# Adding the old state to the output products on VectorE instead of TensorE and ScalarE

## The edit

TensorE's thirteenth product of each output tile, identity times old state, goes, and so does ScalarE's copy of the result from PSUM. VectorE now adds the PSUM bank to the old state in place in `lds`, at the step at which ScalarE made its copy (two behind the step of the product), after that step's scan. The wait for the loaded chunk of the state moves from TensorE to VectorE, and the bank is freed by VectorE.

```diff
-            def product(t, e, ksteps, lhs, rhs, plus=None):
+            def product(t, e, ksteps, lhs, rhs):
                 k, uses = t.bank(*e)
                 pe.wait_ge(mm_free[k], FREE + uses)
                 for n in range(ksteps):
-                    ins = pe.matmul(mm_ps[:, k, 0:TOK], lhs(n), rhs(n), start=(n == 0), stop=(not plus and n == ksteps - 1))
-                if plus:
-                    ins = pe.matmul(mm_ps[:, k, 0:TOK], ident, plus(), start=False, stop=True)
+                    ins = pe.matmul(mm_ps[:, k, 0:TOK], lhs(n), rhs(n), start=(n == 0), stop=(n == ksteps - 1))
                 ins.then_inc(mm_done, 1)
...
-                    def state_before():
-                        c = i // JC
-                        if i % JC == 0:
-                            pe.wait_ge(s_full[c % 2], ((s - 1) * (CHUNKS // 2) + c // 2 + 1) * 16)
-                        return chunk4(lds[:, c % 2, :])[:, :, i % JC, :]
-                    product(t, e, KI, lambda n: w[:, n * P:(n + 1) * P], lambda n: us[:, hf, n * TOK:(n + 1) * TOK], state_before)
+                    product(t, e, KI, lambda n: w[:, n * P:(n + 1) * P], lambda n: us[:, hf, n * TOK:(n + 1) * TOK])
...
-            def copy_out(t, n):
-
-                for j in on(n - COPY_LAG, BACK_STEP):
-                    c, k = j // JC, t.bank("out", j)[0]
-                    act.wait_ge(mm_done, t.made("out", j))
-                    act.activation(chunk4(lds[:, c % 2, :])[:, :, j % JC, :],
-                                   mm_ps[:, k, 0:TOK].rearrange("p (g n) -> p g n", g=HG), ACT.Copy).then_inc(mm_free[k], 1)
...
-                    if t.back is not None:
-                        copy_out(t, n)
...
             def back_step(t, s, h, n):
                 if n == YHAT_STEP:
                     modes(s, h, GROUPS - 1)
+                for j in on(n - COPY_LAG, BACK_STEP):
+                    c, k = j // JC, t.bank("out", j)[0]
+                    if j % JC == 0:
+                        dve.wait_ge(s_full[c % 2], (s * (CHUNKS // 2) + c // 2 + 1) * 16)
+                    dve.wait_ge(mm_done, t.made("out", j))
+                    v = chunk4(lds[:, c % 2, :])[:, :, j % JC, :]
+                    dve.tensor_tensor(v, v, mm_ps[:, k, 0:TOK].rearrange("p (g n) -> p g n", g=HG), ALU.add
+                                      ).then_inc(mm_free[k], 1)
```

## What the kernel has to compute

```python
xp = gn(x).reshape(B, C, 3, H // 3, 3, W // 3).mean(axis=(3, 5))   # 9 tokens per image
h = layernorm(xp_tokens @ pe_w + pe_b)                             # 2048 -> 768
xs, z = split(h @ in_w)                                            # 768 -> 2 x 1536
xc = silu(depthwise_conv3(xs) + conv_b)
delta, Bp, Cp = from(xc @ xproj_w)                                 # delta by softplus
s = exp(delta * A) * s + delta * Bp * xc                           # 9 tokens, 16 states a channel
y = (sum over the states of s * Cp + xc * D) * silu(z)
x = x + resize(y @ out_w, to 24 x 12)                              # 1536 -> 2048
```

## Baseline

| | |
|---|---|
| median of 3 runs | 4439.25 us (4436.82 to 4441.06) |
| profiled execution | 4446.52 us, span 4444.8 us |
| granted TensorE clock, mean | 0.806 |
| busy TensorE / VectorE / ScalarE / GpSimd | 3111.0 / 3348.8 / 1574.4 / 1915.9 us |
| slots of the layers | about 970 to 3700 us |
| ScalarE copies of output products (L1078) | 52.1 us busy (407 ns each); idle before them 469.5 us, 469.3 until TensorE's L901 |
| VectorE scans (L1295) | 980.8 us busy (2554 ns each); idle before them 234.9 us, 110.2 until ScalarE's dA |

### Its profile

How to read it: one execution, slowest core, us unless ns; L and a number is a source line. 1 busy time by engine, 2 the same in 40 slices (tenths; PEclk the granted TensorE clock), 3 DMA queues, 4 the chain that set the end, 5 groups by cost and what they waited for, 6 DMA issues and landing times. The chain is left out here.

```text
span 4444.8 us, 41912 instructions
## 1 busy us (share of the span) xinstructions
PE 3111.0 (70%) x12866; PEld 2258.6 (51%) x12866; DVE 3348.8 (75%) x3164; ACT 1574.4 (35%) x2921; POOL 1915.9 (43%) x1134
## 2 busy tenths in 40 slices
PE   7767765664868869879869779769759167555564
PEld 5545554443646647657647557547637144223232
DVE  6999999249886886886886886886887924565564
ACT  5545543045444345444344444444434400000000
POOL 0000000028686676677677677677667830000000
PEclk9888887776989989989889889879879577555555
DMA  7455452443568568468469469458547337999999
GB/s 305 181 237 214 184 242 121 129 140 89 137 189 225 134 179 229 130 192 231 125 180 242 128 180 245 128 170 239 132 141 207 85 103 286 423 423 423 423 423 397
DMA packets 246093, 954.51 MB, mean 215 GB/s; under 512 B 15552, under 2 KB 85696, under 8 KB 237712
## 3 DMA queue, kind: packets, MB, share of 16 engines
q1 hardware_dynamic: 175264, 649.95, 40.0%
q0 software_dynamic: 36848, 151.38, 17.0%
q10 hardware_dynamic: 33792, 151.00, 8.2%
HBM read 635.83 MB, written 184.32 MB: 185 GB/s over the span
## 5 line engine op out<-in xcount | busy, mean ns | idle before, releaser
L1295 DVE TENSOR_TENSOR_SCAN st<-dA,work_ps 128x1152 f32<-128x1152 f32 x384 | 980.8, 2554 | 234.9 <-ACT dA L1095 110.2
L899 PE MATMUL mm_ps<-us,wring 128*128 128x288 f32 x3072 | 784.9, 413 | 331.8 <-DVE us L296 322.2
L818 POOL TENSOR_TENSOR st<-st,bc 128x1152 f32<-128x1152 f32 x288 | 784.2, 2723 | 360.5 <-DVE st L1295 360.5
L1095 ACT ACTIVATE dA<-xr,neg_a 128x256 f32<-128x256 f32 x1536 | 652.6, 500 | 665.6 <-DVE st L1295 617.5
L899 PEld LDWEIGHTS mm_ps<-us,wring 128*128 128x128 f32 x3072 | 592.6, 194 | 506.1 <-DVE us L296 226.7
L899 PE MATMUL mm_ps<-hid,wring 128*128 128x288 f32 x2304 | 631.0, 437 | 140.0 <-DVE us L1247 63.4
L401 PE MATMUL sums<-xb,st_con 128*128 128x288 f32 x2048 | 531.9, 425 | 207.8 <-DMA xb<-x_dram 207.8
L899 PEld LDWEIGHTS mm_ps<-hid,wring 128*128 128x128 f32 x2304 | 474.2, 207 | 294.5 <-issue 124.4
L401 PEld LDWEIGHTS sums<-xb,st_con 128*128 128x128 f32 x2048 | 407.9, 200 | 331.4 <-issue 214.1
L1486 DVE TENSOR_TENSOR xa<-xa,acc 128x1152 f32<-128x1152 f32 x256 | 336.6, 1351 | 273.0 <-DMA xa<-x_dram 258.8
L1440 PE MATMUL acc<-ap_spread,turned 9*128 9x288 f32 x2048 | 323.5, 737 | 299.7 <-DVE xa L1486 275.8
(11 more groups left out here) (164 smaller groups left out, 3971.7 us busy)
## 6 DMA issues: line engine op xcount, KB each, us to landing
xb<-x_dram SPq DMA_DIRECT2D x64, 2304.0 KB, 14.2
xa<-x_dram SPq DMA_DIRECT2D x64, 2304.0 KB, 49.3
out_dram<-xa ACTq DMA_DIRECT2D x64, 2304.0 KB, 31.1
wring<-outw_dram SPq DMA_DIRECT2D x128, 768.0 KB, 5.9
wring<-inp_dram SPq DMA_DIRECT2D x96, 768.0 KB, 5.0
xr<-st POOLq DMA_DIRECT2D x96, 576.0 KB, 5.7
wring<-pe_dram SPq DMA_DIRECT2D x64, 768.0 KB, 5.2
odd<-st POOLq DMA_DIRECT2D x80, 576.0 KB, 5.1
```

The source lines that it names most:

```text
L818: pool.tensor_tensor(to, v, bc[:, STATE + q * NS:STATE + (q + 1) * NS, :], ALU.mult).then_inc(weighted, 1)
L899: ins = pe.matmul(mm_ps[:, k, 0:TOK], lhs(n), rhs(n), start=(n == 0), stop=(not plus and n == ksteps - 1))
L1095: ins = act.activation(v, d, func, bias=bias, scale=neg_a[:, h, a:a + 1])
L1295: dve.tensor_tensor_scan(st[:, n % NST, :], dA[:, n % NDA, :], drive_ps, 0.0, ALU.mult, ALU.add).then_inc(scanned, 1)
```

## Expected

TensorE was taken to set the pace around the change, then VectorE's remaining steps before the statistics. Middle slots +18, last full slot +4 and ending -8 gave +14 us, 0.3%: 4453 us predicted, likely 4420 to 4485.

## Measured

The edit cost 0.9% of the run time.

The change made the kernel slower: 4479.71 us (median of 4, 4475.79 to 4485.04) against 4438.03 us beside it, a ratio of 1.009 with a 95% interval of 1.0076 to 1.0104, 42 us. The span of the profiled execution grew by 38.2 us, to 4483.0.

What follows compares the result with a forecast made beforehand.

Steps and rivals of the forecast that it cites:

- That the slot would get longer because VectorE loses its lead: Middle slots: VectorE, waiting for each output two steps behind, has done only scan 19 at output 15, not scan 22.
- The tail behind the last product, 26 us: Middle slot, output 15's end to group statistics: steps 20 to 23, mode transform, step sizes and add take 26 us.
- The end of output 15, 4 us earlier: Middle slot on TensorE: output 15 ends at 2759 instead of 2763.3 us, after bank and weight waits.
- The wait for the first bank: Early in a middle slot: output 2 needs output 0's bank, freed after scan 6, about 2 us later than before.
- Waits for weights: TensorE in a middle slot: somewhat more waiting for weights, included in output 15 ending some 4 us earlier.
- The middle slot, +3 us: Each of six middle slots: statistics reached at about 2785 instead of 2781.91 us, +3 us each, +18 in all.
- The last full slot, +4 us: Last full slot: the lost lead costs about 4 us, without normalization behind it.
- the ending, -8 us: Ending slot, products alone: keeps nearly all of the 7.8 us saved on TensorE, entered as -8 us.
- The strongest way to a faster kernel, 4407 us: VectorE's steps fit existing waits, ScalarE is ready sooner; middle slots keep 4 us, ending 8; chance of faster 0.27.

## Looking back

### Why the prediction was right in direction and too small

**The main cause, shown.** VectorE runs its instructions in order and takes part in the recurrence at every one of a slot's 48 steps. ScalarE used to stand between it and the output products, so that VectorE could be some two steps of its program further on when a product ended. With the add it must meet each product itself, and when the last of a slot's sixteen products (output 15) ends it still has four steps, 20 to 23, with a mode transform and the step sizes among them, before the group statistics. The time from the end of that product to the statistics grew from 18.4 to 27.5 us on the mean of six middle slots, 55 us in all, of which 18 us were given back elsewhere in these slots; the last full slot grew by 7.4 us and the ending shrank by as much. In the kernel before, a wait for the product on VectorE, two steps behind it and with nothing else changed, cost 70 us (ratio 1.0162, 1.0145 to 1.0179). The work alone, 112 added operations of 0.43 us without a wait, cost nothing (0.9994, 0.9985 to 1.0004). With the same wait one step later in VectorE's program, the 70 us became 21; with the whole change's adds one step later, its 42 us became 11.

**That the slot would get longer because VectorE loses its lead: right.** The forecast had output 15 met behind scan 19 where scan 21 or 22 had been possible, and the rest of VectorE's program after it as the new path. The trace has exactly that path, and the kernel that only waits shows it by itself.

**The tail behind the last product, 26 us: 27.5 us.** The times below are from the fifth of the six middle slots, which starts at 2637.2 us in the kernel before and at 2664.0 us in the kernel after. 2.4 us of it came from a term taken at its old length. The mode transform at step 20 took 5.0 us before, from its first to its last instruction, and 7.4 us after, in all six middle slots: the second of its eight instructions took 3.11 us instead of 0.68. It started at 2795.66 us, 0.4 us behind a GpSimd product (2795.27 to 2798.23 us) and ended 0.5 us behind it; before, GpSimd had nothing running there, as its product had ended at 2754.58 us and the transform began at 2755.80. By the Trainium skill's page "SBUF — State Buffer" (Terms), VectorE and GpSimd arbitrate for a shared pair of ports, exclusively and for a whole instruction; the trace agrees, with 0.68 us alone and 3.11 us beside. Step 20 took 5.1 us instead of the 4.05 put for it, and the step sizes and step 23 together 6.5 instead of 8.6.

**The end of output 15, 4 us earlier: 0.9 us earlier on the mean, and this is the step that failed.** TensorE does save 0.49 us per output, 7.8 us in a slot; the ending slot, which is products alone, gave 7.4 of them. The wait for the first bank was put at about 2 us and was 2.5 us on the mean of six slots (0.7 to 4.0). Waits for weights grew from 9.6 to 19.7 us over the six slots, 1.7 us each; the forecast had named this, and its 4 us leave about as much for it. What was put at nothing is what such gaps do to the products behind them. Windows of the fifth slot of the kernel after, around a wait of 3.78 us for the bank: us, busy of PE, PEld, DVE, ACT, POOL, then the granted clock, DMA share and GB/s:

```profile
2677.60:2683.40 5.80, 5.80 (x25) 4.35 (x23) 5.63 (x4) 2.70 (x7) 4.90 (x4) 1.00 0.83 218
2683.40:2687.35 3.95, 0.17 (x2) 0.03 (x1) 3.85 (x4) 2.19 (x7) 3.87 (x2) 1.00 0.96 219
2687.35:2700.00 12.65, 12.65 (x45) 9.68 (x46) 12.25 (x11) 4.76 (x13) 11.70 (x9) 0.87 0.53 150
2700.00:2712.50 12.50, 12.50 (x53) 9.52 (x51) 7.06 (x5) 2.04 (x5) 10.17 (x6) 1.00 0.80 202
```

Behind the gap the granted clock was 0.87 over 12.65 us, which is a part of that stretch at 1.2 GHz instead of 2.4. The four outputs took 25.21 us; in a slot in which the same wait was 2.09 us they took 23.52, so the lower clock cost 1.7 us. Two of the six slots show it. Behind the waits for weights all six show it. Timeline of PE, one of them (the second slot), and the wait for weights in the fifth slot of the kernel before, with the output behind it but without its identity product:

```profile
1722.94 14.91 PE L899 MATMUL mm_ps<-us,wring 128*128 128x288 f32 x48 [3.90 <-DMA wring<-outw_dram]
```

```profile
2728.81 6.09 PE L899 MATMUL mm_ps<-us,wring 128*128 128x288 f32 x24 [2.50 <-DMA wring<-outw_dram]
```

The two outputs behind the wait took 13.6 us in four slots and 14.9 to 15.0 in two, where 11.9 us is their time at the full clock (behind one such wait of 3.76 us in the kernel that only left out the identity products); in the kernel before, whose waits for weights were 0.8 to 2.5 us long, the output behind them took 6.09 us at a granted clock of 1.00 in all six. That is 2.1 us per slot, and 0.6 us for the bank, 2.7 us together. With 2.5 us for the bank and 1.7 us for weights it leaves 0.9 of the 7.8 us, as measured. The Trainium skill's page "TensorE: Matmul & The Clock Gate" (What's actually happening) says that a gate passes a share of the clock's pulses by how busy the array has lately been; the trace agrees, 1.00 ahead of the gap and 0.87 behind it.

**The middle slot, +3 us: +6.1 us.** 9.1 us more tail, 0.9 us less before it, and 2.2 us less behind the statistics. The last part was not forecast. It stands in the first two multiplications that open a new channel block behind the statistics, which read two operands from SBUF: 1.92 and 1.41 us before and 0.65 and 0.62 us after in the fifth slot, 3.3 and 1.3 us for both on the mean of six. Why they were slower before was not tried.

**The last full slot, +4 us: +7.4 us; the ending, -8 us: -7.4 us.** In the last full slot TensorE did arrive earlier: output 15 ended 117.0 us into the slot before and 111.5 us after. The lost lead was larger than the 4 us allowed for. Timeline of PE and DVE at the end of output 15, first the kernel before, then the kernel after:

```profile
3437.73 0.65 PE L901 MATMUL mm_ps<-lds,con 128*128 128x288 f32 x2
3438.22 1.36 DVE L1277 TENSOR_TENSOR work_ps<-bc,work_ps 128x1152 f32<-128x1152 f32 x1
```

```profile
3470.52 0.46 DVE L1158 TENSOR_TENSOR lds<-lds,mm_ps 128x288 f32<-128x288 f32 x1 [1.41 <-PE mm_ps L899]
3483.43 1.36 DVE L1267 TENSOR_TENSOR work_ps<-bc,work_ps 128x1152 f32<-128x1152 f32 x1
```

The lines of 1.36 us open step 21. Before, VectorE was there when output 15 ended; after, step 20 and its mode transform still lay ahead, and it got there 13.0 us behind the end of output 15. The rest of the slot grew by the same 13.0 us, from 159.2 to 172.2 us; less the 5.5 us in front that is the growth of 7.4, within rounding.

The sum of the terms was 18 + 4 - 8 = 14 us and is 36.4 + 7.4 - 7.4 = 36.4 us, with 1.2 us before the first slot. The measured time lies in the forecast range, near its upper end; the size of the slowdown, 42 us against 14, was missed.

**The strongest way to a faster kernel, 4407 us, did not come about,** though one half of it is real: without the identity products, and with ScalarE still copying, the kernel took 4412.1 us against 4443.3. The half that VectorE's remaining steps would fit into waits it has anyway is refuted. In the fifth slot VectorE began step 21 2.5 us ahead of the end of output 15 before and 13.0 us behind it after, 15.5 us later. The waits behind it had been 5.5 us: 3.22 before the step sizes, 0.59 before the statistics, and this one before step 23's scan:

```profile
2778.77 2.55 DVE L1295 TENSOR_TENSOR_SCAN st<-dA,work_ps 128x1152 f32<-128x1152 f32 x1 [1.73 <-DMA xr<-st]
```

All three were used up and the step sizes took 1.0 us less, and 9.0 us were left over, the growth of the tail in this slot. The Trainium skill's page "PSUM — Partial Sum Buffer" (The four PSUM rules) offers two ways for a start value other than zero, an identity matmul or an add after evacuation. Here the first costs 0.49 us of TensorE for each output, and the second 0.45 us of VectorE; what decided was neither price, but the wait that came with the second.

### What to carry to other kernels

An operation that moves to an in-order engine brings its wait along. Price the wait by how far that engine's program stands, at the moment the wait ends, from the next thing on the critical path, and compare it with how far it could have run before; idle time on the engine may absorb the work and still not the wait. Where such a move is made, try the place of the operation: one step later here took 42 us down to 11, although the first wait for a PSUM bank then grew from 2.5 to 7.5 us. A saving on TensorE can be spent on gaps that it itself opens, through waits for weights and the lower clock behind them.

### What was not expected of the hardware

- Gaps on TensorE cost time behind them, but not by their length alone. In the kernel after, one of 3.78 us cost 1.7 us more (granted clock 0.87 over 12.65 us, 1.00 ahead of it and after), and one of 2.52 us, waiting for weights, about as much (13.60 us for two outputs). Without the identity products and with ScalarE's copies, two outputs behind a gap of 3.76 us took 11.91 us, the time at the full clock.
- One VectorE subtraction with both operands in SBUF took 0.68 us alone and 3.11 us when a GpSimd product of 2.96 us had started 0.4 us before it, in each of six slots. A shift by a few us in when VectorE comes by decides which of the two it is.
